# Expert tiles of 256 rows with per-tile scattering, and self-attention scores head by head

### What is the reference?

```python
# self-attention: 8 positions of each sequence attend to each other
attn = jnp.einsum('sbhd,tbhd->bhst', q, k) * SCALE
attn = jax.nn.softmax(attn, axis=-1)
attn_vec = jnp.einsum('bhst,tbhd->sbhd', attn, v)
...
# experts
logits = jnp.einsum('bsd,de->bse', x, Wr) * SCALE
_, idx = jax.lax.top_k(logits + rb, K)                     # K = 2 of E = 8
gathered = jnp.take_along_axis(logits, idx, axis=-1)
w = jax.nn.softmax(gathered, axis=-1)
w_full = jnp.sum(jax.nn.one_hot(idx, E, dtype=x.dtype) * w[..., None], axis=-2)
h = jnp.einsum('bsd,edh->bseh', x, W1) * jax.nn.silu(jnp.einsum('bsd,edh->bseh', x, W3))
expert_out = jnp.einsum('bseh,ehd->bsed', h, W2)
out = jnp.einsum('bsed,bse->bsd', expert_out, w_full)
hs = jnp.einsum('bsd,dh->bsh', x, Ws1) * jax.nn.silu(jnp.einsum('bsd,dh->bsh', x, Ws3))
out = out + jnp.einsum('bsh,hd->bsd', hs, Ws2)             # then x = layernorm(x + out)
```

### Which lines change?

Expert rows are padded to tiles of 256 (39 of them), all 16 dense units of 256 tokens go first, and each tile still loads its own weights. Each token's row carries its expert, its token number and its two shares in four more columns; from these VectorE works out, per tile, where each row's result goes (`goals`), weights the result on its way out of PSUM (`take`), and GpSimd scatters it at once (`send`). ScalarE makes the high parts of the weights, GpSimd and VectorE the low parts. The end reads two contiguous arrays and adds them. The router's logits are formed transposed, eight columns of weights at a time, and its best-two search runs chunk by chunk. In self-attention each head's score is a matmul of its own over 64 partitions, on keys `KT` without zero blocks.

```diff
+TILE = 256
+ROUTED = (2 * S * B + E * (TILE - 1)) // TILE * TILE
+ROW = D + 4
...
# self-attention, TensorE: scores
-                    for a in range(2):
-                        pair = 2 * q + a
-                        mm = pe.matmul(bank(key)[:, a * 256:(a + 1) * 256], QT[:, pair, t * P:(t + 1) * P],
-                                       KB[:, pair, t, :], start=False, stop=True, skip_group_check=True)
-                    fill(key, mm)
+                for q0 in parts[::2]:
+                    for a in range(4):
+                        for hh in range(2):
+                            key, pair, own = ("s", t, q0 + hh), 2 * q0 + a, slice(hh * HD, (hh + 1) * HD)
+                            mm = pe.matmul(bank(key)[:, a * P:(a + 1) * P], QT[own, pair, t * P:(t + 1) * P],
+                                           KT[own, pair, t * P:(t + 1) * P], start=False, stop=True,
+                                           skip_group_check=True)
+                            if a == 3:
+                                fill(key, mm)
...
# experts, SyncE
+                def load_rows(j):
+                    if j >= 2:
+                        sp.wait_ge(turned, HEAD + j - 1)
+                        sp.wait_ge(goals_ready, j - 1)
+                    sp.dma_start(xg[:, j % 2].rearrange("p t d -> p (t d)"), xs_v[j]).then_inc(xg_in[j % 2], 16)
...
+                for c in range(CH):
+                    sp.wait_ge(dense_added, c + 1)
+                    sp.dma_start(dense[c], results(0, c)).then_inc(x_in[c], 16)
...
# experts, GpSimd (before: both parts of all three weights, and the gathers at the end)
+                for u in range(DENSE, UNITS):
+                    if u + 1 < UNITS:
+                        split_lo(weight_set(u + 1))    # low parts of w1 and of the front half of w3
+                    if u - 2 >= DENSE:
+                        send(u - 2 - DENSE)            # two indirect DMAs of 128 rows
+                def both(c):
+                    pool.wait_ge(x_in[c], 48)
+                    pool.tensor_tensor(dense[c], dense[c], other[c], ALU.add).then_inc(pooled, 1)
...
# experts, TensorE
+                    first(u, 0)
+                    if u == 0:
+                        ranks()
+                    if DENSE <= u + 1 < UNITS:
+                        turn(u + 1 - DENSE)
+                    first(u, 1)
+                    if u:
+                        second(u - 1)
...
# experts, ScalarE, per unit
+                    if DENSE <= u + 1 < UNITS:
+                        cast(weight_set(u + 1), 0)
+                        cast(weight_set(u + 1), 1)
+                    silu(u, 0)
+                    if DENSE <= u + 1 < UNITS:
+                        j = u + 1 - DENSE
+                        act.wait_ge(turned, HEAD + j + 1)
+                        act.activation(xr[j % 2][0], ps[:, 6 + j % 2, :].rearrange("p (k n) -> p k n", k=KD), ACT.Copy
+                                       ).then_inc(xh_ready, 1)
+                    hi(u, 0)
...
+                    if u >= DENSE:
+                        cast(n, 2)
+                    silu(u, 1)
+                    hi(u, 1)
...
# experts, VectorE
+                def goals(j):
+                    k = j % 2
+                    dve.wait_ge(xg_in[k], 16 * (j // 2 + 1))
+                    if j >= 2:
+                        dve.wait_ge(sent[k], 16 * TT * (j // 2))
+                    own = owner[:, j:j + 1]
+                    link(dve.tensor_scalar(goal[:, 2, :], hole[:, :], float(j * T), None, ALU.add))
+                    eid, token = xg[:, k, :, EID], xg[:, k, :, TOKEN]
...
+                    dve.tensor_tensor(share[:, k, 2, :], share[:, k, 0, :], share[:, k, 1, :], ALU.add).then_inc(goals_ready, 1)
...
+                for u in range(UNITS):
+                    if u >= 2:
+                        take(u - 2)
+                    nxt = DENSE <= u + 1 < UNITS
+                    if nxt:
+                        split_lo(weight_set(u + 1), 1)
+                    product(u, 0)
+                    if nxt:
+                        j = u + 1 - DENSE
+                        dve.wait_ge(xh_ready, HEAD + j + 1)
+                        dve.tensor_tensor(xr[j % 2][1], ps[:, 6 + j % 2, :].rearrange("p (k n) -> p k n", k=KD),
+                                          xr[j % 2][0].bitcast(F32), ALU.subtract).then_inc(xl_ready, 1)
+                    lo(u, 0)
+                    if u == 0:
+                        places()
+                    if u >= DENSE:
+                        split_lo(weight_set(u), 2)
+                    product(u, 1)
+                    lo(u, 1)
+                    if u >= DENSE:
+                        goals(u - DENSE)
+                    if DENSE + 2 <= u < DENSE + 2 + CH:
+                        add_dense(u - DENSE - 2)
```

More of the change, by code:

```diff
@@ L455, in keys @@
                     wait_filled(dve, ("proj", n), c)
[L456 to L460, removed]
+                    ins = dve.tensor_scalar(KT[:, n, :], bank(("proj", n)), bk_sb[:, n:n + 1], None, ALU.add)
                     ins.then_inc(drained[slots.slot(("proj", n))], 1)
@@ L1309, in experts @@
     RSCALE = 1.0 / math.sqrt(D)
[L1310 to L1314, removed]
+    T = TILE
+    TT = T // P
+    TILES = ROUTED // T
+    STEPS = TOK // T
+    DENSE = TOK // T
+    UNITS = DENSE + TILES
+    SETS = TILES + 1
+    HEAD = CH * KD
+    EID, TOKEN, SHARE = D, D + 1, D + 2
+    SECOND = 1 << 14
+    assert TOK + 1 + ROUTED <= SECOND
     with ExitStack() as ctx:
@@ L1333, in experts @@
         w2 = [[sb(f"c_w2_{n}{k}", [P, HB * D], F32R) for n in "hl"] for k in range(2)]
-        raw = sb("c_raw", [P, 3, KD * FF])
-        hT = [sb(f"c_hT_{n}", [P, 2, HB, 512], F32R) for n in "hl"]
+        WS = (w1, w3, w2)
+        raw = sb("c_raw", [P, 2, 3, KD * FF])
+        hT = [sb(f"c_hT_{n}", [P, 2, HB, T], F32R) for n in "hl"]
         gate = sb("c_gate", [P, 2, 512])
         hid = sb("c_hid", [P, 2, 512])
-        xg0 = sb("c_xg", [P, CT, D])
-        yr = sb("c_yr", [P, 2, CT, D])
-        xr = [[xT[2 * k][1], xT[2 * k + 1][1]] for k in range(2)]
+        xg = sb("c_xg", [P, 2, TT, ROW])
+        yr = sb("c_yr", [P, 2, TT, D])
         def over(name, c, n):
             return nc.alloc_sbuf_tensor_at(f"c_{name}{c}", [P, CT, D], F32, offset=xT_at[c][n])[:, :, :]
-        xg = [xg0[:, :, :], over("xg_over", 4, 1)]
-        dense = [over("dense", c, 0) for c in range(EARLY)]
-        took = [over("took", a, 1) for a in range(4)]
+        xr = [[xT[k][1][:, :, n * T:(n + 1) * T] for n in range(2)] for k in range(2)]
+        dense = [over("dense", c, 0) for c in range(CH)]
+        other = [raw[:, 0, c, :].rearrange("p (t d) -> p t d", d=D) if c < 2 else over("other", c, 1) for c in range(CH)]
         wr = sb("c_wr", [P, KD, E])
@@ L1419, in experts @@
         xg_in = [sem(f"c_xg_in{k}") for k in range(2)]
[L1420 to L1425, removed]
+        goals_ready = sem("c_goals_ready")
+        sent = [sem(f"c_sent{k}") for k in range(2)]
         ychain = sem("c_ychain")
+        dense_added = sem("c_dense_added")
+        pooled = sem("c_pooled")
         var_ready = sem("c_var_ready")
@@ L1434, in experts, with last_unit, wait_split, logit_bank @@
         x2_v = x2_dram.rearrange("s (t p) d -> s p t d", p=P)
-        SETS = TILES + 2
-        def chunk_of(u):
-            return u if u < EARLY else u - TILES
         def weight_set(u):
[L1441 to L1452, removed]
-        def x_bank(n):
-            return n % 6
+            return 0 if u < DENSE else u - DENSE + 1
+        def last_unit(n):
+            return DENSE - 1 if n == 0 else DENSE + n - 1
+        def x_bank(n):
+            return n % 5
+        def wait_split(eng, n, m):
+            for part in w_ready[m]:
+                eng.wait_ge(part, n + 1)
+        def logit_bank(c):
+            return ps[:, 7 - 2 * (c % 2), (c // 2) * CT * E:(c // 2 + 1) * CT * E]
+        def results(half, c):
+            return ys[half * SECOND + 1 + c * 512:half * SECOND + 1 + (c + 1) * 512].rearrange("(t p) d -> p t d", p=P)
         with nc.Block() as block:
@@ L1460, in _, with load_x @@
             def _(sp):
[L1461 to L1467, removed]
+                def load_x(c):
+                    sp.dma_start(y[:, c * CT:(c + 1) * CT, 0:D], x2_v[c]).then_inc(x_in[c], 16)
@@ L1479, in _ @@
                 for m, src in enumerate((Ws1, Ws3, Ws2)):
-                    load_w(m, src)
+                    load_w(0, m, src)
+                for c in range(4, CH):
+                    load_x(c)
                 sp.wait_ge(owners_ready, 1)
[L1482 to L1485, removed]
+                for n in (1, 2):
+                    e = owner_of(n)
+                    for m, w in enumerate((W1, W3, W2)):
+                        load_w(n, m, of_expert(w, e))
@@ L1486, in _ @@
                 sp.wait_ge(scattered, 16 * 2 * NT)
[L1487 to L1507, removed]
@@ L1508, in _ @@
```

(226 more changed lines are left out.)

418 lines of the change are left out of this document (156 added, 262 removed).

### What did one profiled run look like?

The page is one execution under the profiler, slowest core; times in us unless marked ns, Lnnn a source line. Parts: engine busy times, 40 slices in busy tenths (PEclk is TensorE's granted clock), DMA queues, the critical chain, the costliest instruction groups (busy, mean ns, idle before and its releaser), DMA issues. The chain is left out here.

```text
span 3535.9 us, 49255 instructions
## 1 busy us (share of the span) xinstructions
PE 3036.4 (86%) x15836; PEld 2157.9 (61%) x15836; DVE 2422.1 (69%) x3578; ACT 1344.3 (38%) x1987; POOL 1742.2 (49%) x1225
## 2 busy tenths in 40 slices
PE   6999999698898889889898988988897848888880
PEld 5888888555555545555554654555465737777770
DVE  4556655677987897888889878878976515443444
ACT  2222222354454445445444544544452212222221
POOL 3222222265575475566556555655753265554445
PEclk9999999899999999999999999999997879999995
DMA  7000010110100100100100100101002133343313
GB/s 251 13 14 13 14 25 13 31 48 13 43 25 19 43 19 24 44 13 25 49 13 19 49 19 14 54 13 43 25 19 78 53 109 113 119 138 126 119 57 110
DMA packets 114621, 178.90 MB, mean 51 GB/s; under 512 B 15904, under 2 KB 81696, under 8 KB 114336
## 3 DMA queue, kind: packets, MB, share of 16 engines
q1 hardware_dynamic: 96400, 146.46, 13.8%
q0 software_dynamic: 6144, 16.79, 1.5%
q10 hardware_dynamic: 11792, 12.06, 1.0%
HBM read 96.62 MB, written 45.09 MB: 40 GB/s over the span
## 5 line engine op out<-in xcount | busy, mean ns | idle before, releaser
L1081 ACT ACTIVATE raw<-b_ps 128x1024 f32<-128x1024 f32 x512 | 505.6, 1022 | 459.3 <-PE b_ps L853 392.0
L1225 DVE TENSOR_SCALAR raw<-raw 128x1024 f32<-128x1024 f32 x512 | 580.2, 1139 | 115.3 <-ACT raw L1081 112.4
L964 PE MATMUL b_ps<-raw 128*64 128x512 f32 x2048 | 512.3, 622 | 113.3 <-DVE raw L1225 112.7
L852 PE MATMUL b_ps<-b_QQ,b_KT 128*128 128x512 f32 x1024 | 434.7, 424 | 14.9 <-DMA b_QQ<-b_QQ 7.9
L822 POOL TENSOR_TENSOR b_acc<-b_acc,raw 128x512 f32<-128x512 f32 x256 | 373.1, 1457 | 85.5 <-DVE raw L1225 53.5
L853 PE MATMUL b_ps<-b_QQ,b_KT 128*128 128x512 f32 x1024 | 405.4, 396 | 0.0
L826 POOL TENSOR_TENSOR b_acc<-b_acc,raw 128x512 f32<-128x512 f32 x256 | 389.3, 1521 | 20.1
L805 POOL TENSOR_TENSOR b_QQ<-raw,b_QQ 128x512 fp32r<-128x512 f32 x128 | 165.2, 1290 | 406.1 <-ACT b_QQ L1031 406.1
L964 PEld LDWEIGHTS b_ps<-raw 128*64 128x64 f32 x2048 | 126.9, 138 | 371.8 <-issue 198.4
L852 PEld LDWEIGHTS b_ps<-b_QQ,b_KT 128*128 128x128 f32 x1024 | 194.0, 189 | 247.7 <-issue 187.2
L1667 PE MATMUL c_ps<-c_xT_l,c_w_h 128*128 128x512 f32 x864 | 289.8, 405 | 58.9 <-DVE c_xT_l L1895 58.9
(11 more groups left out here) (249 smaller groups left out, 7166.8 us busy)
## 6 DMA issues: line engine op xcount, KB each, us to landing
c_raw<-in_L_ffn_W_dram SPq DMA_DIRECT2D x69, 512.0 KB, 4.1
b_QQ<-b_QQ SPq DMA_DIRECT2D x128, 256.0 KB, 3.7
xs<-zeros ACTq DMA_DIRECT2D x1, 11776.0 KB, 60.3
c_ys<-c_yr SPq DMA_DIRECT2D x23, 512.0 KB, 6.1
b_rows<-in_ctx_dram SPq DMA_DIRECT2D x9, 1024.0 KB, 7.7
c_xg<-xs SPq DMA_DIRECT2D x12, 512.0 KB, 5.3
c_xg_over<-xs SPq DMA_DIRECT2D x11, 512.0 KB, 5.4
a_xt<-in_x_dram SPq DMA_DIRECT2D x72, 64.0 KB, 2.2
```

Of the source, the lines that this page charges most:

```text
L852: pe.matmul(bank(key, a), k, QQ[:, n % 2, hh, 0, :], start=True, stop=False)
L964: mm = pe.matmul(bank(key)[hh * HD:(hh + 1) * HD, :], V[:, t, (2 * p + hh) * HD:(2 * p + hh + 1) * HD], probs[:, at_step(j, hh), (t % 2) * ...
L1081: ins = act.activation(probs[:, at_step(j, hh), :], both(key), ACT.Exp, scale=SCALE)
L1225: dve.tensor_scalar(pr, pr, HI, LO, ALU.min, ALU.max).then_inc(clipped, 1)
```

### How fast was the old version?

| what | value |
|---|---|
| time, median of 3 runs | 3536.05 us (3535.86 to 3536.07) |
| time of the profiled execution | 3537.6 us, its span 3535.9 us |
| mean granted clock of TensorE | 0.945 of full speed |
| busy, 300 to 595 us (self-attention) | TensorE 291.43 of 295 us, VectorE 177.98, ScalarE 77.62, GpSimd 75.48 |
| busy, 3000 to 3100 us (expert tiles) | TensorE 87.22 of 100 us, VectorE 47.74, ScalarE 27.23, GpSimd 52.10; DMA share 0.40 at 127 GB/s |
| busy, 3470 to 3536 us (end) | TensorE 0, VectorE 27.23, ScalarE 12.44, GpSimd 33.31 |
| first transposes of the expert stage, last matmul over | 2713.5 us, about 3435.5 us |

### Faster or slower?

Change in run time: -1.6%.

The changed kernel takes 3482.68 us (median of 4 runs, 3480.32 to 3485.83), against 3535.95 us for the kernel before in the same comparison: ratio 0.9844, 95% interval 0.9831 to 0.9857. It is faster by 53 us. I had forecast 3400 us, with a range of 3315 to 3465, so the time lies above the range.

A forecast was written before the change was run, and what follows sets the result against it. TensorE was taken to bound self-attention and the row loop the expert tiles; 3536 less 45 (self-attention), 50 (matmuls ending earlier) and 35 (end) made 3406 us. Predicted 3400 us, range 3315 to 3465.

The forecast's parts named there:

- the sum for one turn of that loop: Expert tiles: load 4, transposes 1, first-layer half 2.9, silu to roundings 3.1, goals 1.5 make 12.5 us; 39 tiles 488 us.
- the mis-sized term: Expert tiles, loop: VectorE's goals, last in its unit, take 1.5 us before the buffer of rows is freed.
- The mean of 0.94 us: Expert tiles, loop: VectorE's part of the 3.1 us for silu, product and two roundings, taken as 0.94 us.
- The strongest way to a slower kernel: Weight loads and shared splitting stretch a tile to 17 us, score matmuls do not overlap: about 3625 us; chance of slower 0.04.
- The second mis-sized term: Expert tiles, first-layer half: 24 matmuls of 256 columns take 2.87 us, entered in the loop as 2.9.
- the loop itself bounds the tiles: Expert tiles: TensorE needs 9.6 us a tile but waits for the next rows, so the row loop sets 12.5 us.
- my estimate for a kernel without the loop: Expert tiles: without the row loop, at 10 us a tile, the kernel would take 3310 us.
- For self-attention I had 45 us: Self-attention: paired score matmuls cut score time from about 110 to about 55 us; 45 us counted as saved.
- where I had counted 14: Before the expert tiles: the sixteen dense units start about 14 us earlier, near 2755 us.
- where I had 65: End after the last matmul: contiguous reads and one sum per chunk take about 65 us instead of 100, 35 us saved.
- my sum of 3406 us: Whole kernel: 3536 minus 45 for self-attention, 50 for matmuls ending earlier and 35 for the end gives 3406 us.
- where I had 492: Expert tiles: they start near 2894 us, as before, and matmuls end near 3386 instead of 3435 us.

The follow-up runs named there:

- the scores alone: Kernel before with only the self-attention change; expert stage, row width of 256 and clearing of the rows as before: 3502.70 us, ratio 0.9906.
- the scatters ahead of it: Changed kernel with later split and third row buffer, GpSimd's two tasks of a tile exchanged, scatters before low parts: 3373.09 us, ratio 0.9523.

### Why was the prediction right in its direction and wrong in its size?

- The main cause of the outcome, 53 us gained where 136 were forecast, is the pace of the expert tiles: 14.46 us a tile of 256 where I had 12.5, 39 times, about 76 us. Two operations of the goals, on two columns each, waited 2.4 and 1.1 us for GpSimd's low parts of the weights and stood in the loop that brings the next rows. With GpSimd's split held back until the goals were done, and nothing else changed, the kernel took 3336.0 us, 147 us less, and those two operations 0.22 and 0.16 us.
- The step that failed is the sum for one turn of that loop, 12.5 us: 4 us for the load of the rows, 1 for the transposes, 2.9 for the first-layer half (24 matmuls), 3.1 for silu to rounding, and 1.5 for the goals. In the tile that was read it is 2.7, 0.8, 5.1, 2.3 and 4.35, some 15.3. The goals are the mis-sized term: eight operations do take 1.3 us, but not beside GpSimd. I had added up VectorE's work from isolated durations while the change moved GpSimd's work to the same moment. The load, the transposes and the silu part were each too large, by 2.3 us together, and by luck hid that much of the 5.1 us that the goals and the first-layer half were short; with the goals clear of GpSimd a tile took 10.7 us, less than the sum.
- The warning stood in the trace of the kernel before. The mean of 0.94 us that I used for the low part of the hidden rows mixes 0.69 us and, about once a tile, 1.1 to 2.75 us beside GpSimd's low parts. The strongest way to a slower kernel, as I had put it, did name the shared splitting, at 17 us a tile, but no operation inside the loop that it would hold up.
- The second mis-sized term goes with the first: the 24 matmuls after the wait for rows took 3.7 to 5.1 us and not 2.9. In the tile read they came 0.21 us apart through the half, at a granted clock of 0.51, later ones 0.12 us, at 1.00: the lower and the higher level of the clock (1.2 and 2.4 GHz). TensorE had waited some 3.5 us for the rows. The granted clock was 0.86 over the tiles, 0.98 before; with the split held back it was 0.96 to 1.00 in most of them.
- That the loop itself bounds the tiles was right. With a third buffer of rows, and the goals still held up, the kernel took 3360.2 us and the wait for rows was gone. But my estimate for a kernel without the loop, 10 us a tile, was not reached: with the third buffer a tile took 11.2 us, and with the third buffer and the later split together 12.3, with a wait of 2.9 us a tile for the scatter of two tiles back.
- For self-attention I had 45 us; the scores alone gave 35. Pairs of score matmuls do run side by side (0.068 us of busy time a record, each 0.28 long), but the four masks of a tile, now issued together, take 0.3 us each and not 0.22, and the score matmuls of a tile take 1.98 us, more than half of the 3.44 before; so a tile of 128 rows gave 1.1 us and not 1.7. In the whole change only 22 us were left at the first transposes of the expert stage, where the scores alone had brought 32: the first spread of probabilities began 10.6 us later than with the scores alone. The clearing of the expert rows, which runs beside the first weight loads, costs the start: issued later, and nothing else changed, it let that spread begin 21.7 us earlier, and the kernel took 3465.1 us, 18 us less. I had not put the clearing into the sum at all. That its wider rows account for the 10.6 us is likely, but not shown.
- The routing head gave 29 us where I had counted 14: logits with the router's columns as weights need 6 matmuls a chunk and not 16, and the best-two search is done behind them. The end came to 54.6 us where I had 65. These two made up for part of the tiles' loss, which is luck for the forecast. In all, against my sum of 3406 us, the tiles took 78 us more (569.5 from their first transposes to the last matmul, where I had 492) and self-attention gave 23 less, while the head with the dense units gave 12 more and the end 10 more.

The Trainium skill, in SBUF — State Buffer, section Who interferes with whom, says that VectorE and GpSimd share one pair of ports as an exclusive lock: a VectorE instruction with two SBUF inputs contends with a GpSimd instruction that reads SBUF, one in a two-port mode contends with GpSimd too, whichever issues first keeps the pair for its whole instruction while the other blocks, and a VectorE instruction with at most one SBUF input outside those modes does not contend. The traces here agree: 1.14 us in place of 0.16 for the two-column sum of two SBUF inputs, 4.64 in place of 1.23 for VectorE's low part of the third weight, w2, with two GpSimd instructions ahead of it (seen with the third buffer, the later split and the scatters ahead of it), and an unchanged 0.87 us for the weighting that reads PSUM. Which of the two conditions the other two-column operation met (one tile and one column of scalars, 2.38 us in place of 0.22) is not shown.

### What carries over to other kernels?

When work is split over VectorE and GpSimd, ask not only whether each has room but what VectorE's next instructions are at the moment GpSimd starts; a two-column operation in a loop can cost as much as GpSimd's largest one, here 2.4 us. A group's mean hides this; its minimum, median and maximum show it. Look in the trace for short operations whose end falls on the end of another engine's long one, and order the two by a wait: here one wait gave more than the whole change. And change one loop at a time: a cure brings a loop of its own, as the wait did from the goals over the split and the scatter, and a second cure can lengthen it, as the third row buffer did on top of the wait (12.3 us a tile in place of 10.7).

### What was not expected of the hardware?

A stall of VectorE for the length of a GpSimd instruction was seen on operations of 128x2 elements (216 ns alone, 2381 ns at the median). The lower clock after TensorE's waits of 3.5 us was seen to last through most of a 24-matmul half, up to 5.1 us for it in place of 2.9; after a wait of 0.6 us, with GpSimd's split held back, a half took 2.96 us.
